# GpSimd's queue loads the x pieces of blocks 2 to 7, with other first loads and earlier residual loads, in an eight-core macaron layer

### What does this kernel compute?

```python
# x: (2, 4096, 2048) f32; W1 2048x2048; V, U: 8 experts of rank 64; 16 heads of 128, latent 64
def ffn(x):                       # on layernorm(x)
    h = relu(x @ W1 + b1)
    alpha = softmax(h @ W2 + b2)  # over 8 experts
    return einsum(alpha, U @ (V @ x))
x = x + 0.5 * ffn(layernorm(x))            # phase 1, blocks 0 to 7
n = layernorm(x)                           # latent_k = n @ Wk.T, latent_v = n @ Wv.T
x = x + attn(n)                            # causal softmax over latents, extra band of 64,
                                           # v_up, then Wo
x = x + 0.5 * ffn(layernorm(x))
```

### What does the change do?

- First loads: x pieces 0 and 1 are issued ahead of the constants `cf` and `cb`; tiles 1 to 3 of block 0 and the four tiles of block 1 come as one 1 MB load each in place of two of 512 KB; tile 3 goes to `xsb[:, 0:2048]`; the W2 load of GpSimd comes later; VectorE's first copy, which needs the constants, moves behind its first `XP`.
- The x pieces of blocks 2 to 7 (48 loads of 512 KB) are issued by GpSimd, behind the same signal of the `XN` step, and no more by SyncE.
- The residual pieces 14 and 15 of block 0 get slots of their own (`xe`, free parts of `mix` and `mix2`), loaded ahead of their use.
- `FZ` and its rows of `XH` in block 1's back half, the interleaving of block 7's tail with the first Q parts, and the steps `QX` to `QM` of query tile 1 change places; three semaphores of `FZ` become one.

```diff
-    o += h[:3] + [('FZ', 0, 0, 0), ('XH', 0, 0, 0)] + h[3:4] + e[3][2]
+    o += h[:2] + [('FZ', 0, 0, 0)] + h[2:3] + [('XH', 0, 0, 0)] + h[3:4] + e[3][2]
...
-Q1_AT = (('QX', 3), ('QN', 4), ('QR', 5), ('QL', 7), ('QM', 10))
+Q1_AT = (('QX', 2), ('QN', 3), ('QR', 4), ('QL', 6), ('QM', 8))
...
-    o += u7[5:8] + [('T', 7, 3, 0)] + q[1][4:] + u7[8:11] + q[2][:4]
-    o += u7[11:14] + q[2][4:6] + [('A', 0, 0, 0)] + q[2][6:] + u7[14:]
-    o += [('FZ', 7, 0, 0), ('XH', 7, 0, 0)] + q[3][:4]
-    o += q[3][4:6] + [('KT', 7, 0, 0), ('XH', 7, 1, 0), ('KM0', 0, 0, 0)]
...
+    o += u7[5:8] + [('T', 7, 3, 0)] + u7[8:9] + q[1][4:] + u7[9:13]
+    o += q[2][:2] + [('A', 0, 0, 0)] + q[2][2:4] + u7[13:]
+    o += [('FZ', 7, 0, 0), ('XH', 7, 0, 0)] + q[2][4:] + q[3][:2]
+    o += [('KT', 7, 0, 0), ('XH', 7, 1, 0), ('KM0', 0, 0, 0)] + q[3][2:4]
...
-N_XS = {n: i for i, n in enumerate([6, 7] + list(range(16, 64)))}
+N_XS = {n: i for i, n in enumerate(range(16, 64))}
...
+XE_LIST = [('U', 0, 14), ('U', 0, 15)]
+XA_LIST = [k for k in count_of('U') if k[1] < NB and k not in XE_LIST]
...
+        xe = [mix[:, 2048:3072].bitcast(F32), mix2[:, 1024:2048].bitcast(F32)]
...
         @block.gpsimd
-            g.wait_ge(R['xsp'][4], 16)
+            g.wait_ge(R['xsp'][3], 16)
             for m in range(3):
                 load_w1(m)
-            for n in range(8, 12):
-                load_x1(n)
+            for t in range(2):
+                load_x1(t)
...
+                elif st == 'V' and a == 0 and b == 0:
+                    g.wait_ge(S['z'], N_Z[('Z', 1, 1)])
+                    for i in range(3):
+                        load_xs(XS_LIST[i])
+                elif st == 'XN' and a >= 2:
+                    n = 8 * a + b
+                    if N_XS[n] + 3 < len(XS_LIST):
+                        g.wait_ge(S['xh2'], N_XN[key])
+                        load_xs(XS_LIST[N_XS[n] + 3])
...
         @block.sync
+            for n in range(2):
+                load_xs(n)
             y.dma_start(out=cf[:, :], in_=cf_in[:, :]).then_inc(S['cfl'], 16)
             y.dma_start(out=cb[:, :], in_=cb_in[:, :]).then_inc(S['cbl'], 16)
-            for n in range(8):
-                load_xs(n)
+            for t, buf in ((1, xh[1][:, 4096:8192].bitcast(F32)),
+                           (2, x1buf[:, :]), (3, xsb[:, 0:2048])):
+                y.dma_start(out=buf, in_=xt[t]).then_inc(
+                    R['xsp'][t + 1], 16)
...
-                    if n >= 16 and N_XS[n] + 3 < len(XS_LIST):
-                        load_xs(XS_LIST[N_XS[n] + 3])
...
-                    for i in range(3):
-                        load_xs(XS_LIST[2 + i])
                     for i in range(4):
                         load_xa(i)
+                    y.wait_ge(S['fold'], 5)
+                    for nn in (2, 3):
+                        y.dma_start(out=xe[nn - 2],
+                                    in_=xt[3][:, 512 * nn:512 * nn + 512]
+                                    ).then_inc(S['xel'], 16)
...
-                elif st == 'W1' and 2 <= a < 6 and b % 4 == 2:
-                    m = 4 * (a - 2) + b // 4
+                elif st == 'W1' and 3 <= a < 7 and b % 4 == 2:
+                    m = 4 * (a - 3) + b // 4
```

More of the change, by code:

```diff
@@ L357, in phase2_order @@
     o += u7[2:4] + [('T', 7, 2, 0)] + u7[4:5] + q[1][:4]
-    o += u7[5:8] + [('T', 7, 3, 0)] + q[1][4:] + u7[8:11] + q[2][:4]
-    o += u7[11:14] + q[2][4:6] + [('A', 0, 0, 0)] + q[2][6:] + u7[14:]
-    o += [('FZ', 7, 0, 0), ('XH', 7, 0, 0)] + q[3][:4]
-    o += q[3][4:6] + [('KT', 7, 0, 0), ('XH', 7, 1, 0), ('KM0', 0, 0, 0)]
-    o += q[3][6:]
+    o += u7[5:8] + [('T', 7, 3, 0)] + u7[8:9] + q[1][4:] + u7[9:13]
+    o += q[2][:2] + [('A', 0, 0, 0)] + q[2][2:4] + u7[13:]
+    o += [('FZ', 7, 0, 0), ('XH', 7, 0, 0)] + q[2][4:] + q[3][:2]
+    o += [('KT', 7, 0, 0), ('XH', 7, 1, 0), ('KM0', 0, 0, 0)] + q[3][2:4]
     o += [(st, 0, 0, 0) for st in ('QS', 'QX', 'QN', 'QR')]
-    o += q[4][:2] + [('KM1', 0, 0, 0)] + q[4][2:4]
-    o += [('QL', 0, 0, 0), ('QM', 0, 0, 0), ('A', 1, 0, 0), ('QS', 1, 0, 0)]
-    o += q[4][4:7] + [('QT', 0, 0, 0)] + q[4][7:]
+    o += q[3][4:6] + [('KM1', 0, 0, 0)] + q[3][6:]
+    o += [('QL', 0, 0, 0), ('QM', 0, 0, 0)] + q[4][:2] + [('A', 1, 0, 0)]
+    o += q[4][2:4] + [('QS', 1, 0, 0)] + q[4][4:7] + [('QT', 0, 0, 0)]
+    o += q[4][7:]
     at = placed()
@@ L450 @@
 N_FOLD = {t: n + 1 for n, t in enumerate(FOLDS)}
-XA_LIST = [k for k in count_of('U') if k[1] < NB]
+XE_LIST = [('U', 0, 14), ('U', 0, 15)]
+XA_LIST = [k for k in count_of('U') if k[1] < NB and k not in XE_LIST]
 N_XA = {k: n + 1 for n, k in enumerate(XA_LIST)}
@@ L542 @@
            'zte', 'sm', 'ez', 'v', 'sp', 'tp', 'st_', 'u', 'kvf', 'kvp',
-           'x1', 'b2', 'fz', 'lnf', 'r2', 'fzv', 'kve', 'kn', 'kt', 'kte',
+           'x1', 'b2', 'fz', 'xel', 'fzv', 'kve', 'kn', 'kt', 'kte',
            'xh2', 'x2p', 'x1st', 'wm', 'fold',
@@ L549 @@
            'w1sv', 'wql', 'one')
-RINGS = {'xsl': 3, 'xsp': 6, 'x1p': 8, 'xal': 4, 'fsl': 5, 'fos': 4, 'w1l': 16,
+RINGS = {'xsl': 3, 'xsp': 5, 'x1p': 4, 'xal': 4, 'fsl': 5, 'fos': 4, 'w1l': 16,
          'x2l': 4, 'wrl': 4, 'yst': 4, 'x2s': 2, 'x2r': 4, 'xnd': 3,
@@ L723, in piece @@
             if n < 6:
-                return xs0[n], R['xsp'][n], 16
+                return xs0[n], R['xsp'][n if n < 2 else n // 2 + 1], 16
+            if n < 8:
+                return xs[n - 6], R['xsp'][4], 16
             if 8 <= n < 16:
-                return xs1[n - 8], R['x1p'][n - 8], 16
+                return xs1[n - 8], R['x1p'][(n - 8) // 2], 16
             i = N_XS[n]
@@ L1145, in dve @@
         def dve(v):
[L1146 to L1150, removed]
             for tok in ORDER:
@@ L1175, in dve @@
                     n = N_XP[key]
+                    if n == 1:
+                        v.wait_ge(S['cfl'], 16)
+                        v.wait_ge(S['cbl'], 16)
+                        v.tensor_copy(
+                            vtok[:, :].rearrange("p (t c) -> p t c", c=65)[
+                                :, :, 64], valid)
                     v.wait_ge(S['x2p'], N_X[key])
@@ L1241, in dve @@
                     if a < NB:
-                        i = N_XA[key] - 1
-                        v.wait_ge(R['xal'][i % 4], 16 * (i // 4 + 1))
                         g, nn = b // 4, b % 4
-                        dst = xa[i % 4][:, :]
+                        if key in XE_LIST:
+                            v.wait_ge(S['xel'], 32)
+                            src = xe[b - 14]
+                        else:
+                            i = N_XA[key] - 1
+                            v.wait_ge(R['xal'][i % 4], 16 * (i // 4 + 1))
+                            src = xa[i % 4][:, :]
+                        dst = src
                         if g == 3:
@@ L1254, in dve @@
                             dst, bank_of(key)[:, :], sg[a % 3][:, g:g + 1],
-                            xa[i % 4][:, :], ALU.mult,
-                            ALU.add).then_inc(S['x1'], 1)
+                            src, ALU.mult, ALU.add).then_inc(S['x1'], 1)
                         v.wait_ge(S['x1'], n)
@@ L1280, in dve @@
                     op.then_inc(S['fz'], 1)
-                    v.wait_ge(S['r2'], a + 1)
+                    v.wait_ge(S['fz'], 3 * a + 3)
                     v.tensor_tensor(kvs[:, :], r2[:, :], sg[a % 3][:, :],
@@ L1320, in dve @@
                 elif st == 'FN':
-                    v.wait_ge(S['r2'], a + 9)
+                    v.wait_ge(S['fz'], 3 * a + 27)
                     v.scalar_tensor_tensor(nb[:, :], mv2[:, 6:7], -1.0,
@@ L1543, in act @@
                     mv3 = mv2[:, :].rearrange("p (t c) -> p t c", t=4)
-                    s.wait_ge(S['fz'], n)
+                    s.wait_ge(S['fz'], 3 * n - 2)
                     s.activation(tmp2[:, c0:4], mv3[:, c0:4, 1], AF.Ln,
-                                 bias=epsc).then_inc(S['lnf'], 1)
-                    s.wait_ge(S['lnf'], n)
+                                 bias=epsc).then_inc(S['fz'], 1)
+                    s.wait_ge(S['fz'], 3 * n - 1)
                     s.activation(r2[:, c0:4], tmp2[:, c0:4], AF.Exp,
-                                 scale=-0.5).then_inc(S['r2'], 1)
+                                 scale=-0.5).then_inc(S['fz'], 1)
                 elif st == 'XH' and a < NB:
@@ L1596, in pool @@
             g.memset(kt_sb[64:65, :], 1.0).then_inc(S['one'], 1)
-            g.dma_start(out=w2p[:, :], in_=w2_in[:, :]).then_inc(S['w2l'], 16)
             def load_w1(m):
@@ L1622, in load_y8, with load_xs @@
                                             R['y8l'][h % 4], 16)
-            def load_x1(n):
+            def load_xs(n):
                 buf, sem, _ = piece(n)
@@ L1629, in load_x1 @@
                             ).then_inc(sem, 16)
-            g.wait_ge(R['xsp'][4], 16)
+            def load_x1(t):
+                w = (vw, uw)[t // 2]
+                g.dma_start(
```

(15 more changed lines are left out.)

### Where does the old version spend its time?

The page is one execution under the profiler, slowest core; times in us unless marked ns, Lnnn a source line. Parts: engine busy times, 40 slices in busy tenths (PEclk is TensorE's granted clock), DMA queues, the critical chain, the costliest instruction groups (busy, mean ns, idle before and its releaser), DMA issues.

```text
span 1337.9 us, 28270 instructions; the slowest of 8 cores (1322.0 to 1337.9 us)
## 1 busy us (share of the span) xinstructions
PE 1285.9 (96%) x9707; PEld 680.1 (51%) x9707; DVE 592.0 (44%) x1135; ACT 536.2 (40%) x1003; POOL 96.8 (7%) x151
## 2 busy tenths in 40 slices
PE   3899997989999999999999999899999999999999
PEld 2555544435445555454454454465555555555544
DVE  5400564553554644635535527665654241225304
ACT  4511222322331232322321110488888888886110
POOL 6000000000000000000001000221011010000000
PEclk9999998989999999999999999999999999999999
DMA  9999674997996996994949846204452112216753
GB/s 203 214 171 173 156 183 109 155 204 185 173 232 161 227 220 150 224 235 120 202 114 225 199 113 156 81 24 168 143 174 81 49 64 73 88 49 204 254 204 126
DMA packets 155655, 210.32 MB, mean 157 GB/s; under 512 B 90112, under 2 KB 100608, under 8 KB 151680
## 3 DMA queue, kind: packets, MB, share of 16 engines
q1 hardware_dynamic: 139104, 163.39, 47.0%
q0 software_dynamic: 16416, 45.13, 19.8%
HBM read 174.44 MB, written 46.14 MB: 165 GB/s over the span
## 4 chain that ended last, share of the span: by engine, by line
PE 82%; DMA 7%; DVE 3%; issue 3%; SPq 2%; ACT 2%; POOL 0%; DVEq 0%; ACTq 0%; POOLq 0%
PE ps_w L784 26%; PE ps_m L943 7%; PE ps_m L884 7%; PE ps_w L1075 6%; PE ps_m L834 6%; PE ps_m L1135 4%; PE ps_m L1075 3%; DMA xa<-xt 3%; PE ps_m L1033 3%; PE ps_x L1108 3%; PE ps_kv L1108 3%; DMA uw<-xt 2%; PE ps_kv L889 2%; PE ps_m L895 2%; PE ps_w L834 2%
## 5 line engine op out<-in xcount | busy, mean ns | idle before, releaser
L784 PE MATMUL ps_w<-xh,w1s 128*128 128x512 bf16 x1984 | 449.8, 381 | 1.2 <-DMA w1s<-w 1.2
L784 PEld LDWEIGHTS ps_w<-xh,w1s 128*128 128x128 bf16 x1984 | 189.4, 98 | 224.7 <-issue 12.5
L1519 ACT ACTIVATE hb<-ps_w,cf_sb 128x512 bf16<-128x512 f32 x126 | 86.1, 683 | 404.9 <-PE ps_w L784 293.0
L943 PE MATMUL ps_m<-uw,sT 128*128 128x512 bf16 x588 | 145.0, 380 | 6.1 <-DVE x1buf L1253 4.3
L1075 PE MATMUL ps_w<-w1s,kt_sb 65*128 65x512 bf16 x384 | 141.8, 381 | 5.5 <-ACT vupt_sb L1590 1.6
L884 PE MATMUL ps_m<-vw,xh 128*128 128x512 bf16 x480 | 134.8, 384 | 7.2 <-DVE vtok L1302 7.0
L1590 ACT ACTIVATE vupt_sb<-ps_w 128x512 bf16<-128x512 f32 x179 | 104.2, 599 | 24.5 <-PE ps_x L1108 12.1
L1253 DVE SCALAR_TENSOR_TENSOR xa<-ps_m,sg,xa 128x512 f32<-128x512 f32 x96 | 71.5, 745 | 92.7 <-PE ps_m L943 86.3
L1590 ACT ACTIVATE q2l_sb<-ps_w 128x512 bf16<-128x512 f32 x179 | 103.7, 599 | 18.5 <-PE ps_x L1108 9.6
L889 PE MATMUL ps_kv<-wkv_sb,xh 128*128 128x128 bf16 x480 | 106.0, 221 | 0.0
L943 PEld LDWEIGHTS ps_m<-uw,sT 128*128 128x128 bf16 x588 | 54.5, 98 | 63.3 <-issue 8.0
(11 more groups left out here) (198 smaller groups left out, 1501.3 us busy)
## 6 DMA issues: line engine op xcount, KB each, us to landing
xa<-xt SPq DMA_DIRECT2D x128, 256.0 KB, 6.7
xsb<-xt SPq DMA_DIRECT2D x50, 512.0 KB, 7.4
w1s<-w_d SPq DMA_DIRECT2D x32, 512.0 KB, 3.4
x_d<-x1buf SPq DMA_DIRECT2D x12, 1024.0 KB, 6.5
w1s<-w POOLq DMA_DIRECT2D x16, 512.0 KB, 42.5
mix<-wq POOLq DMA_DIRECT2D x32, 256.0 KB, 9.3
w_d<-w1s SPq DMA_DIRECT2D x16, 512.0 KB, 9.2
mix<-wop POOLq DMA_DIRECT2D x32, 256.0 KB, 6.6
```

The source lines that it names most:

```text
L784: mm = t.matmul(pw[:, :], w1s[:, 2048 * b + 128 * k:2048 * b + 128 * k + 128], xh[a % 2][:, 512 * k:512 * k + 512], start=(k == 0), stop=( ...
L943: mm = t.matmul(pu[:, :], sl[:, 128 * c:128 * c + 128], uw[:, 2048 * c + 512 * nn: 2048 * c + 512 * nn + 512], start=(c == 0), stop=(c == 3))
L1519: s.activation(hb_of(a, b)[:, :], pw[:, :], AF.Relu, bias=b1[:, b:b + 1]).then_inc(S['relu'], 1)
```

### How long did it take before?

| what | value |
|---|---|
| time, median of 3 runs | 1334.14 us (1332.36 to 1336.12) |
| the profiled execution | 1339.39 us, span 1337.9 us |
| spans of the cores | 1322.0 to 1337.9 us |
| PE (TensorE matmul) busy | 1285.9 us, 96% |
| DVE, ACT, POOL busy | 592.0, 536.2, 96.8 us |
| DMA queue q1 hardware_dynamic (SyncE's) | 163.39 MB, 47.0% of 16 engines |
| DMA queue q0 software_dynamic (GpSimd's) | 45.13 MB, 19.8% of 16 engines |
| PE busy, 0 to 33 us | 11.61 us |
| PE busy, 33 to 67 us | 29.75 us |
| PE busy, 200 to 400 us | 186.89 us |
| PE busy, 400 to 800 us | 399.78 us |
| PE busy, 800 to 1338 us | 524.91 us |

### Did it help?

Slower: a run takes 1.3% more time than it did.

The changed kernel took 1354.68 us at the median (1353.4 to 1357.82); the kernel before, on the same chip, 1335.13 us. The ratio is 1.0134 (95% interval 1.0104 to 1.0165): 1.3% slower. In some executions of any of these kernels one die is granted a lower clock and takes some per cent longer; the ratios and the means over cores leave those out.

A forecast was written before the change was run, and what follows sets the result against it. TensorE, busy 96% of the span, was taken to bound the kernel. Savings of 8 (first stall), 2 (second stall) and 1 us (start) made 11, of which 9 were kept: 1325 us, range 1314 to 1336 us.

The forecast's parts named there:

- The step that failed: X pieces of blocks 2 to 7: taken off SyncE's queue, they cost nothing on GpSimd, which is 7% busy.
- The rival in the prediction: X pieces on GpSimd's dearer queue: 50 us more, about 2 us of TensorE waits in each of six blocks, 1342 us; slower: 0.11.
- the one behind the late residual piece of block 0: TensorE's stall at 200 to 220 us: 7.0 us idle, about 3 us of clock loss; 8 of 10 us saved.
- the one at 250 to 290 us: TensorE's second stall, behind residual pieces: 4.3 and 1.8 us, about 2 us of clock; 2 of 8 us saved.
- The start: 20.8 us of waits for the first scaled pieces shorten by the issue of two constants, about 1 us.
- My sum of 11 us: Savings at first stall, second stall and start: 8 + 2 + 1 = 11 us, of which 9 kept.

### Why was the prediction wrong?

**Main cause.** I forecast 1325 us; the kernel took 1354.7 us. The x pieces of blocks 2 to 7, 48 loads of 512 KB, as a stream of their own beside SyncE's queue cost more than all the rest brings. With them put back on SyncE and every other part of the change kept, the kernel took 1321.6 us, 0.65% faster than before; with them moved alone, in the kernel before, it took 1371.6 us, 3.15% slower. That the place of these loads costs the time is shown from both sides; how it does so is shown in part.

**The step that failed** is the sentence that the x pieces, taken off SyncE's queue, cost nothing on GpSimd, which is 7% busy. I asked what the issuing engine had free and not what the transfers would run beside. From 200 to 600 us the median transpose took 14.5 us to land in the changed kernel, 9.4 us before and 8.2 us with the x pieces back on SyncE; ScalarE's longest wait for a store of normalized rows was 14.2 us, against 9.3 and 7.8 us. On SyncE's queue an x piece stood behind the transpose of its step; on GpSimd's it starts with it, though it is needed only three pieces later. Against the kernel with the pieces on SyncE, GpSimd's loads for the folded weights (9.1 to 12.6 us), residual pieces (7.2 to 8.2 us, though 9.7 us before the change) and the x pieces themselves (7.9 to 10.9 us) landed later too. The Trainium skill, in "DMA: Bandwidth & Descriptors", section "Queues, rings and completion order", says that a DMA engine goes round-robin between the queue rows that have work, packet by packet. The landing times agree: the transfers of both queues got slower. No run here shows single packets.

**How it reached TensorE.** ScalarE waited up to 14.2 us (9.3 us before) for a store to free a buffer, with the gate's exponential behind it; V then waited 17.7 us in all. With the exponential moved ahead those waits vanished, yet the kernel took 1349.6 us: TensorE still idled 19.6 us from 200 to 800 us, 12.9 of them for transposes. So the late transfers reach TensorE by more than one link. TensorE idled 29.2 us from 200 to 800 us in the changed kernel, 13.3 us before, and none on the same core with the x pieces on SyncE. The lower granted clock around the stalls cost another 8.8 us, by its busy time for the same matmuls on that core (1288.8 against 1280.0 us).

**The rival in the prediction** had the direction, late transposes in each block, and gave 1342 us. Its reason, a dearer packet time of the software queue, isn't needed for a loss: on ScalarE's hardware queue the same pieces cost the slowest core as much, 1354.4 us, and the mean of the eight cores rose to 1333.0 us (1317.1 us on SyncE, 1342.5 us on GpSimd). Nor is that packet time a price of the bytes: with GpSimd's x pieces held until the transpose had landed, both queues' packet time fell from 962 to 872 us for the same bytes. Its 2 us for each of six blocks was too small as well; idle time over the kernel with the pieces on SyncE is 29.2 us, about 5 us a block, and the clock comes on top.

**What held, and what was luck.** Both stalls were read rightly: the one behind the late residual piece of block 0 (7.0 us) and the one at 250 to 290 us (6.1 us) are gone in the kernel with the x pieces on SyncE, and the granted clock there went back to 1.00. For the second I had counted only 2 of 8 us. The start was sized rightly in the mean: busy time of TensorE in the first 67 us rose from 43.0 to 43.8 us over the eight cores, though on the core that I had read it rose by 3.8 us. My sum of 11 us, of which I kept 9, lies near the 9.2 us that the change measured without its x pieces on GpSimd, but that is partly luck. The core that I had read gained 23 us (1337.9 to 1314.8 us), twice my sum, and it wasn't typical: before the change TensorE idled 13.3 us there from 200 to 800 us, and 3.3 us on core 1. I gave slower a chance of 0.11; with DMA shares of 0.9 and more in that stage that was far too little.

**What isn't settled.** The order of x piece and transpose in one queue accounts for little: with the piece ahead, still on SyncE, transposes took 11.9 us and the kernel 1330.0 us, ratio 0.9954 against 0.9935. So the median landing of transposes doesn't tell whether a kernel loses; ScalarE's longest wait for a store goes with the loss better (14.2 to 15.0 us in the three kernels with the pieces free on a second queue and the exponential in its old place, 7.8 to 9.3 us in the three with them on SyncE's), but no run changed that alone. With each piece on GpSimd held back until its transpose had landed, transposes took 6 us, but the kernel 1356.1 us; with GpSimd's loads for the folded weights put ahead of the held piece it took 1350.2 us. TensorE then waited 19.0 and 16.1 us for the fold loads. Whether a second queue that holds up nothing would be free wasn't shown. The split of the 27 us between late stores, transposes and residuals is open too.

### What carries over to other kernels?

Where the DMA engines are busy for most of a stage, ask of each transfer what it will run beside, not whether the issuing engine has time: 48 prefetches as a second stream cost 2.0% here, and the same prefetches ahead of the urgent transfers in one queue 0.2%, which isn't clear of noise. Look for waits that are long and cost nothing yet (here ScalarE's 9.3 us for a store, with 0.2 us of loss on TensorE): they show where slack is nearly gone. When a change has several parts, run it with each doubtful part alone undone; here the rest was a gain of 9 us hidden under a loss three times as large.

### What did the runs show that I had not expected?

- The packet time of the same 208.5 MB was 859 us (x pieces held back, fold loads first) to 962 us (the changed kernel), by what ran beside what. A per-megabyte figure read from it isn't a price.
- The issue of a transpose held SyncE's queue for up to 19.8 us in the changed kernel (median 3.3), against 7.6 us (median 1.9) with the x pieces behind it in the same queue. With the x pieces on ScalarE's queue it was 15.7 us. So a second busy queue also delays all that SyncE issues next.
- With the x pieces on ScalarE's queue three cores of the profiled execution lost nothing: they took 1312.6 to 1316.2 us, as with the pieces on SyncE (1314.0 to 1318.6 us), and five took 1338.9 to 1354.5 us. In the other executions the cores spread without such a gap (1323.6 to 1351.3 us in one). Nothing here says why.
